# Gated delta-rule block, one core: fewer extra products on TensorE in the last twelve chunks, and a stretched finish for tiles 9 to 14

## The chip, the cores and the metric

The kernel runs on one core of a Trainium2 chip. The metric is the device time of one execution in microseconds (us), from the runtime's clock; the profile of one execution gives, beside it, the span from the first to the last instruction. Engines by their short names: PE is TensorE (PEld its weight loads), DVE is VectorE, ACT is ScalarE, POOL is GpSimd, SP is SyncE, which here only issues DMA transfers. Each engine works through its own list of instructions in order; between engines only semaphores order the work.

## What is computed

One transformer-like block over 2048 tokens of width 128: a gated delta-rule attention (8 heads, keys of 128, values of 32) whose state is carried from token to token, a residual with layer norm, a three-layer network with weights of plus and minus one, again a residual with layer norm.

```python
q = l2norm(silu(conv4(x @ Wq))); k = l2norm(silu(conv4(x @ Wk))); v = silu(conv4(x @ Wv))
# per token and head
state = a * (state - b * (state @ k) k^T) + b * v k^T
o     = state @ q
out   = o * rsqrt(mean(o*o) + 1e-5) * o_norm_w * silu(x @ Wg)
x = layernorm(x + out @ Wo)
h = 2 * relu(s0 * concat(x, -x) @ sign(k0)); h = 2 * relu(s1 * h @ sign(k1)); y = s2 * h @ sign(k2)
x = layernorm(x + y)
```

## The kernel before

The 2048 tokens are 32 chunks of 64; two chunks make a tile of 128 (16 tiles), four chunks a batch of 256 (8 batches), eight chunks a group (4 groups). The recurrence over tokens is written in chunk form: inside a chunk a small triangular system is solved with an inverse that is made ahead for a whole group, and only the state goes from chunk to chunk.

The order of all work is written out by hand in `order` (line 95). Every step is put at a time on an artificial clock on which a chunk takes PHASE = 15 units. `program` (212) sorts the steps for each engine by that time plus an offset in LATER (66), so an engine's list is a fixed sequence; the artificial times have no other effect. The steps that matter here:

- A chunk, in CHUNK (91): `solve` on PE (line 1306), ACT copies the solution (756), `state` on PE (1318), DVE adds the decayed state (1023), `read` on PE for the next chunk (1287), on DVE its scaling and the next right-hand side (1002, 1008), `readq` (1295), `outs` (1328), `o` on DVE (1036). Besides `keys` (1277 on PE, 994 on DVE).
- The finish of a tile, in FINISH (89), ten steps over 25.5 units, that start one chunk after the tile's second chunk: `rms` (DVE 1045 to 1052; on SP the load of the residual), `gated` (ACT 760 to 765, DVE 1059 and 1061), `turn_o` (PE 1337, ACT 772), `mix` (PE 1345, DVE 1072 and the statistics 1064 and 1066), `ln1` (ACT 778 to 782, DVE 1081), `split` (PE 1351, ACT 789, DVE 1088), `up` (PE 1360, ACT 796, DVE 1095), `mid` (PE 1370, ACT 803, DVE 1095), `down` (PE 1379, DVE 1101 and statistics), `ln2` (ACT 807 to 811, DVE 1113; on SP the store). `gated`, `ln1` and `ln2` each begin on ACT with an explicit load of the table for logarithm and exponential.
- Once per batch `gate` (PE 1226, ACT 708 with its own table, POOL 609): in chunks 20, 24 and 28 of the part in question.
- Once per group the inversion, 30 steps of two DVE operations each (972, 975), for the last group in chunks 20 to 22, followed by DMA transfers of its blocks (505, 514). Then for each tile `turn` (DVE 984), `cross1` (PE 1260, ACT 740) and `cross2` (PE 1270, ACT 747), from which the tile's solves take their matrices: for the last group in chunks 23 to 26.
- `project`, the projections of a batch (1180), which are PE's largest work and end in chunk 19.

From chunk 20 on, where no projections are left, PE has extra products: a `fill` step (line 1200) multiplies four times 128x128 by 128x256 (line 1205) into a projection bank that nobody reads. FILL_CHUNK (58) gives ten artificial times in each of the last 12 chunks, FILL_TAIL (59) the number of such steps spread over 28 units behind the last chunk, while tile 15 is finished: 120 + 24 = 144 steps, 576 products.

The tile `x1` holds the input of both layer norms of a tile (x3 is another name for it), and `mv` and `rstd` serve both too; the semaphore `fin_done` counts the tiles whose last step on DVE (`ln2`) is done.

Of the kernel before, what the change touches and what calls it, by code (L numbers as in the profile page):

```python
# [45 lines left out]
TPG = 4  # L46
# [8 lines left out]
PARTS = ((0, 0), (0, 1), (1, 0))  # L55
SLOTS = 7
PHASE = 15.0
FILL_CHUNK = (0.3, 0.6, 1.5, 4.3, 4.6, 5.2, 10.5, 11.5, 12.5, 13.5)
FILL_TAIL = 24
HEADS = (0, 4, 1, 5, 2, 6, 3, 7)  # L60
NSTEP = len(HEADS) + 1
LN_EXP = "natural_log_exp_and_others"
# [32 lines left out]
def order(groups):  # L95

    batches = groups * TPG // TPB
    out = []

    def put(t, name, s, i):  # L100

        out.append((t, name, s, i))

    def project(t, b, span):

        step = span / NSTEP
        for pos in range(NSTEP):
            put(t + step * pos, "begin", b, pos)
            put(t + step * (pos + 0.5), "proj", b, pos)
            if pos % 2 and pos < NSTEP:  # L110
                put(t + step * (pos + 1) + 2.5, "norm2", b, pos // 2)
        put(t + span - 0.5, "logs", b, 0)
        put(t + span + 3.5, "cneg", b, 0)

    def relate(t, s, j):

        put(t, "decay", s, j)
        put(t + 4.0, "scores", s, 2 * j)
        put(t + 5.0, "scores", s, 2 * j + 1)

    def invert(t, s, span):

        for i in range(1, B - 1):
            put(t + span * (i - 1) / (B - 2), "invert", s, i)
        put(t + span, "blocks", s, 0)

    def cross(t, s, j):

        put(t, "turn", s, j)
        put(t + 1.2, "cross1", s, j)  # L130
        put(t + 3.2, "cross2", s, j)

    def finish(t, s, j, scale=1.0):

        for name, at in FINISH:
            put(t + at * scale, name, s, j)

    for p in range(NSTEP // 2):
        for b in range(2):
            for k in range(2):  # L140
                t = -170.0 + 3.1 * (4 * p + 2 * b + k)
                put(t, "begin", b, 2 * p + k)
                put(t + 1.5, "proj", b, 2 * p + k)
            put(t + 6.0, "norm2", b, p)
    for b in range(2):
        put(-120.4 + 3.1 * b, "begin", b, NSTEP - 1)
        put(-118.9 + 3.1 * b, "proj", b, NSTEP - 1)
        put(-114.0 + 3.5 * b, "logs", b, 0)
        put(-110.5 + 3.5 * b, "cneg", b, 0)
        put(-106.0 + b, "vals", b, 0)  # L150
    put(-114.5, "cum", 0, 0)
    for j in range(TPG):
        relate(-109.0 + 3.0 * j, 0, j)
    put(-92.0, "units", 0, 0)
    project(-112.0, 2, 60.0)
    invert(-85.0, 0, 26.0)
    for j in range(TPG):
        put(-58.0 + 0.1 * j, "block", 0, j)
    for hh in range(2):
        put(-56.0 + hh, "keys", 0, hh)  # L160
    for k, name in enumerate(("read", "readq", "gpq")):
        put(-54.0 + k, name, 0, 0)
    cross(-20.0, 0, 0)

    for s in range(groups):
        more = s + 1 < groups
        for c in range(CPG):
            t = PHASE * (CPG * s + c)
            j, odd = c // 2, c % 2
            for name, ahead, at in CHUNK:  # L170
                g = CPG * s + c + ahead
                if g < CPG * groups:
                    put(t + at, name, g // CPG, g % CPG)
            if j + 1 < TPG:
                put(t + 6.0, "keys", s, 2 * j + 2 + odd)
            elif more:
                put(t + 6.0, "keys", s + 1, odd)
            if c + 1 < TPG:
                cross(t + 9.0, s, c + 1)
            if c % CPB == 0:  # L180
                put(t + 3.0, "gate", 2 * s + c // CPB, 0)
            if c % 2 and (more or c + 1 < CPG):
                finish(t + PHASE, s, j)
        t = PHASE * CPG * s
        if more:
            relate(t + PHASE * 1 + 4, s + 1, 0)
            relate(t + PHASE * 2 + 1, s + 1, 1)
            relate(t + PHASE * 3 + 3.5, s + 1, 2)
            relate(t + PHASE * 3 + 7.5, s + 1, 3)
            put(t + PHASE * 3 + 15, "units", s + 1, 0)  # L190
            invert(t + PHASE * 4 + 9, s + 1, 33.0)
            for j in range(TPG - 1):
                put(t + PHASE * 7 + 1 + 0.1 * j, "block", s + 1, j)
            cross(t + PHASE * 7 + 9, s + 1, 0)
            put(t + PHASE * 8 - 0.1, "block", s + 1, TPG - 1)
            put(t + PHASE * 3 + 11, "vals", 2 * s + 2, 0)
            put(t + PHASE * 7 + 4, "vals", 2 * s + 3, 0)
    for b in range(3, batches):
        project(PHASE * (4 * b - 13), b, PHASE * 4)
    end = PHASE * CPG * groups  # L200
    finish(end + 2, groups - 1, TPG - 1)
    n = 0
    for c in range(CPB * batches - 12, CPB * batches):
        for at in FILL_CHUNK:
            put(PHASE * c + at, "fill", n, 0)
            n += 1
    for k in range(FILL_TAIL):
        put(end + k * 28.0 / FILL_TAIL, "fill", n + k, 0)
    return out
# [7 lines left out]
def post_ln_block(nc, x, Wq, Wk, Wv, Wa, Wb, Wg, Wo, A_log, dt_bias, conv_q, conv_k, conv_v, o_norm_w,  # L217
# [10 lines left out]
    HH = H // 2  # L228

    steps = order(NG)  # L230
    on_pe = program(steps, "pe")

    ring_use, proj_use, pair_use, logs_before = {}, {}, {}, {}
    for st in on_pe:
        name, s, i = st
# [10 lines left out]
    with ExitStack() as ctx:  # L246
# [3 lines left out]
        def sem(name):  # L250
            return ctx.enter_context(nc.semaphore(name))
# [146 lines left out]
        y_step, y_ln, y_rstd, fin_done = sem("y_step"), sem("y_ln"), sem("y_rstd"), sem("fin_done")  # L398
# [34 lines left out]
        def wait_ring(eng, step):  # L433

            eng.wait_ge(ring_done, ring_use[step] + 1)
            return ring_bank[ring_use[step] % 3]
# [391 lines left out]
        def _(dve):  # L828
# [234 lines left out]
            def layer_stats(src, step_sem, base):  # L1063
                vec.bn_stats(stats[:, :], src).then_inc(step_sem, 1)
                dve.wait_ge(step_sem, base + 2)
                vec.bn_aggr(mv[:, :], stats[:, :]).then_inc(step_sem, 1)

            def mix(s, j):
                tile = TPG * s + j
                ps = wait_ring(dve, ("mix", s, j))  # L1070
                dve.wait_ge(xres_in[tile % 2], 16 * (tile // 2 + 1))
                vec.tensor_tensor(x1[:, :], ps[:, 0:P], xres[:, tile % 2, :], ALU.add
                                             ).then_inc(ln_step, 1)
                dve.wait_ge(ln_step, 3 * tile + 1)
                layer_stats(x1[:, :], ln_step, 3 * tile)
# [31 lines left out]
            def ln2(s, j):  # L1107
# [3 lines left out]
                if tile >= 2:  # L1111
# [3 lines left out]

            do = {"decay": decay, "scores": scores, "invert": invert, "turn": turn, "keys": keys,
                  "read": read, "gpq": gate_read, "state": new_state, "o": outputs, "rms": rms, "gated": gated, "mix": mix,
                  "ln1": ln1, "split": split, "down": down, "ln2": ln2}
            for name, s, i in program(steps, "dve"):
# [306 lines left out]
```

## Time and profile before

| | us |
|---|---|
| runs, median of 2 (lowest to highest) | 682.1 (680.78 to 683.41) |
| the profiled execution, its own time | 686.21 |
| its span, first to last instruction | 684.4 |
| PE, DVE, ACT, POOL busy in the span | 604.9, 348.4, 303.0, 150.7 |
| mean granted TensorE clock (share of full speed) | 0.924 |

How to read the profile: a view of groups of instructions by line gives how often one ran, its busy time and its mean; the view of busy time by stretch gives for each window the busy time of each engine, the granted TensorE clock as a share of 2.4 GHz (only 1.00 and 0.50 occur at any moment; a window between shows a mixture), the DMA engines' share and GB/s; the timeline lists merged instructions in order of time, with the idle time just before them and what ended it in brackets; the chain of waits follows the work that ended last back from the end, at each step to what released it. A PE product's duration contains its way through the array, so consecutive products overlap; what a series costs is read from start to start.

### The profile page before, as it was taken

The page shows a single profiled execution, that of the slowest core. Times are in us where ns is not written, and L with a number is a line of the kernel's source. Part 1 is how long each engine was busy: PE and PEld are TensorE (multiplying, and loading weights), DVE is VectorE, ACT ScalarE, POOL GpSimd, SP SyncE. Part 2 cuts the span into 40 slices and gives each one's busy share as a digit, 9 for nine tenths or more (in the row PEclk, how much of TensorE's full clock was granted, in tenths as well). Part 3 has the DMA queues.
Part 4 walks back from the last instruction along what each step waited for, and adds up shares of the span by engine and source line. Part 5 has one row for each costly group of instructions (what it writes and reads, how often), then busy time and mean ns, then how long its engine had stood idle before and what let it go on. Part 6 is the DMA issues. An engine that isn't in the chain of part 4 may idle for free.

```text
span 684.4 us, 21539 instructions
## 1 busy us (share of the span) xinstructions
PE 604.9 (88%) x9350; PEld 512.9 (75%) x9350; DVE 348.4 (51%) x885; ACT 303.0 (44%) x531; POOL 150.7 (22%) x169
## 2 busy tenths in 40 slices
PE   4689989926989999899999998999899699999997
PEld 4568877725877888678788877787778588788886
DVE  0785414590144568643445596334357954434442
ACT  3333264112245654654566536546524325334343
POOL 1066634301321322023213211232121001001000
PEclk8599999976999999999999999999789889789999
DMA  5810001102000010210000102100001020000000
GB/s 175 241 36 1 3 1 26 39 22 42 2 13 11 13 45 10 45 29 2 17 12 14 45 9 47 26 3 17 10 13 45 9 57 17 10 2 10 10 10 6
DMA packets 49039, 19.58 MB, mean 29 GB/s; under 512 B 38064, under 2 KB 45488, under 8 KB 48944
## 3 DMA queue, kind: packets, MB, share of 16 engines
q1 hardware_dynamic: 48944, 18.20, 11.2%
q8 instruction: 74, 1.21, 0.7%
q14 instruction: 21, 0.17, 0.1%
HBM read 12.94 MB, written 5.24 MB: 27 GB/s over the span
## 4 chain that ended last, share of the span: by engine, by line
PE 69%; DVE 14%; issue 7%; ACT 3%; DMA 3%; SPq 2%; POOL 1%; DVEq 0%; POOLq 0%
PE bank L1180 20%; PE bank L1205 8%; PE bank L1370 5%; PE recur_ps L1318 4%; DVE prod L972 4%; PE bank L1215 4%; DVE unit L975 3%; PE bank L1250 3%; PE recur_ps L1306 2%; PE bank L1251 2%; PE bank L1241 2%; PE bank L1277 2%; PE recur_ps L1328 2%; PE recur_ps L1295 2%; PE recur_ps L1287 2%
## 5 line engine op out<-in xcount | busy, mean ns | idle before, releaser
L1180 PE MATMUL bank<-x,w_taps 128*128 128x256 f16 x1728 | 218.7, 282 | 6.5 <-DVE w_taps L887 5.9
L1180 PEld LDWEIGHTS bank<-x,w_taps 128*128 128x128 f16 x1728 | 165.6, 100 | 38.9 <-issue 9.9
L603 POOL TENSOR_TENSOR sq<-kq 128x512 f32<-128x512 f32 x64 | 68.3, 1068 | 307.0 <-ACT kq L702 301.2
L1205 PE MATMUL bank<-x,w_taps 128*128 128x256 f16 x576 | 78.4, 286 | 0.0
L702 ACT ACTIVATE kq<-bank 128x512 f32<-128x512 f32 x64 | 38.2, 597 | 82.7 <-PE bank L1180 82.5
L1205 PEld LDWEIGHTS bank<-x,w_taps 128*128 128x128 f16 x576 | 54.7, 102 | 9.7
L975 DVE TENSOR_TENSOR unit<-unit,prod 128x30 f32<-128x30 f32 (+14 forms) x120 | 45.3, 378 | 4.1
L994 DVE TENSOR_TENSOR keyd<-bank,dend 128x512 f32<-128x512 f32 x32 | 22.0, 690 | 48.1 <-PE bank L1277 48.0
L972 DVE TENSOR_TENSOR prod<-unit 128x30 f32<-128x30 f32 (+14 forms) x120 | 43.4, 362 | 2.3
L633 POOL TENSOR_TENSOR state_g<-state,decay_end 128x256 f32<-128x256 f32 x32 | 20.3, 635 | 99.0 <-DVE state L1023 99.0
L1095 DVE SCALAR_TENSOR_TENSOR h<-bank,h 128x512 f16<-128x512 f32 x32 | 22.0, 687 | 36.9 <-ACT h L796 31.5
L1215 PEld LDWEIGHTS bank<-ones,sq 128*64 128x64 f32 x1024 | 32.9, 139 | 9.6 <-issue 4.9
L702 ACT ACT_TABLE_LOAD x31 | 39.8, 1283 | 0.6
L1215 PE MATMUL bank<-ones,sq 128*64 128x1 f32 x1024 | 35.4, 199 | 4.8 <-POOL sq L603 4.8
L1250 PE MATMUL bank<-kq 128*64 128x64 f32 x512 | 35.3, 234 | 3.8 <-DVE dec L944 2.3
L1318 PEld LDWEIGHTS recur_ps<-sol,keyd 64*128 64x128 f32 x512 | 32.7, 196 | 7.6 <-issue 6.9
L1250 PEld LDWEIGHTS bank<-kq 128*64 128x64 f32 x512 | 30.9, 140 | 8.9 <-DVE h L1095 3.0
L1318 PE MATMUL recur_ps<-sol,keyd 64*128 64x32 f32 x512 | 36.3, 283 | 0.0
L1251 PE MATMUL bank<-kq 128*64 128x64 f32 x512 | 34.2, 228 | 0.0
L1061 DVE TENSOR_TENSOR o_t<-o_t,orms 128x256 f32<-128x256 f32 x16 | 8.3, 520 | 49.6 <-ACT orms L765 49.5
L1370 PE MATMUL bank<-h,w 128*128 128x128 f16 x512 | 32.8, 225 | 0.5 <-DVE h L1095 0.3
L1023 DVE TENSOR_TENSOR state<-recur_ps,state_g 128x256 f32<-128x256 f32 x32 | 13.6, 424 | 37.9 <-PE recur_ps L1318 37.3
(150 smaller groups left out, 959.2 us busy)
## 6 DMA issues: line engine op xcount, KB each, us to landing
kq<-in_L_attn_conv_k SPq DMA_DIRECT2D x8, 256.0 KB, 9.2
kq<-in_L_attn_conv_q SPq DMA_DIRECT2D x8, 256.0 KB, 9.3
scratch<-nmat SPq DMA_DIRECT2D x64, 32.0 KB, 1.7
unit<-scratch SPq DMA_DIRECT2D x4, 512.0 KB, 3.2
scratch<-unit SPq DMA_DIRECT2D x16, 128.0 KB, 2.2
umat<-scratch SPq DMA_DIRECT2D x64, 32.0 KB, 2.0
nmat<-in_L_attn_x SPq DMA_DIRECT2D x4, 256.0 KB, 3.4
xres<-in_L_attn_x SPq DMA_DIRECT2D x16, 64.0 KB, 2.0
```

Source lines behind the costliest of these rows:

```text
L603: nc.gpsimd.tensor_tensor(sq[:, pos % 2, :].rearrange("p (n t) -> p n t", t=2 * C), src, src, ALU.mult).then_inc(sq_done, 1)
L702: nc.scalar.activation(batch_of(b, HEADS[pos]), ps, ACT.Silu, scale=1 / W_SCALE).then_inc(silu_done, 1)
L972: vec.tensor_tensor(cut, over(unit[:, 0:i, i], n), unit[:, i, i + 1:B].unsqueeze(1).to_broadcast([P, i, n]), ALU.mult).then_inc(inv_step, 1)
L975: vec.tensor_tensor(unit[:, 0:i, i + 1:B], unit[:, 0:i, i + 1:B], cut, ALU.add).then_inc(inv_step, 1)
L994: vec.tensor_tensor(keyd[:, tile % 2, HH * hh:HH * hh + HH, :], ps[:, :].rearrange("p (h k) -> p h k", k=P), over(dend[:, s % 2, j, HH * h ...
L1180: last = mm(proj_bank[proj_use[b, pos] % 2][:, slot * BT:(slot + 1) * BT], w_taps[:, 2 * pos + slot, w_part, j, :], x16[:, x_part, b * BT ...
L1205: mm(proj_bank[n % 2][:, 0:BT], w_taps[:, 0, 0, k, :], x16[:, 0, k:BT + k], start=(k == 0), stop=(k == 3))
L1215: last = mm(norm_of(b)[side(hh), col:col + 1], sq[:, hh, (2 * n + w) * C:(2 * n + w + 1) * C], ones[:, :], start=True, stop=True)
L1250: mm(dst[:, 0:C], k_cols, k_cols, start=True, stop=True)
L1251: last = mm(dst[:, C:2 * C], k_cols, q_cols, start=True, stop=True)
L1318: last = mm(state_ps[:, hh, h * VD:(h + 1) * VD], keyd[side(hh), c // 2 % 2, HH * a + h, :], sol[side(hh), h * VD:(h + 1) * VD], start=Tru ...
L1370: last = mm(ps[:, cols], w1[:, k, cols], h1[:, part, k * P:(k + 1) * P], start=(k == 0 and part == 0), stop=(k == 3 and part == 1))
```

## The change

Three things. FILL_CHUNK has three times instead of ten, and FILL_TAIL is 10 instead of 24, so 36 + 10 = 46 extra steps are left of 144 (184 products of 576). The FINISH steps of a tile are put 1.35 times as far apart where the tile's number is 9 or more; the call for tile 15 (line 201) has no factor, so it is tiles 9 to 14. As the lists of PE, ACT, DVE and SP are sorted by these times, the order on each of them changes from chunk 20 on. And DVE waits in `mix` until the tile before has passed `ln2`.

```diff
-FILL_CHUNK = (0.3, 0.6, 1.5, 4.3, 4.6, 5.2, 10.5, 11.5, 12.5, 13.5)
-FILL_TAIL = 24
+FILL_CHUNK = (0.3, 4.3, 11.5)
+FILL_TAIL = 10
...
             if c % 2 and (more or c + 1 < CPG):
-                finish(t + PHASE, s, j)
+                finish(t + PHASE, s, j, 1.0 if TPG * s + j < TPG * groups - 7 else 1.35)
...
                 dve.wait_ge(xres_in[tile % 2], 16 * (tile // 2 + 1))
+                if tile >= 1:
+                    dve.wait_ge(fin_done, tile)
                 vec.tensor_tensor(x1[:, :], ps[:, 0:P], xres[:, tile % 2, :], ALU.add
```

The order on PE of a pair of chunks (28 and 29), by the sort keys; F is an extra step:

```
before: solve28 F F F gate7 state28 F F F turn_o13 keys30 read29 mix13 outs28 readq29 F F F F split13
        solve29 F F up13 F state29 F mid13 F F keys31 read30 down13 outs29 readq30 F F F F
after:  solve28 F down12 gate7 state28 F keys30 read29 turn_o13 outs28 readq29 mix13 F
        solve29 F split13 state29 F keys31 up13 read30 outs29 readq30 mid13 F
```

## Rows read from the trace of the kernel before

**Rows 1.** The page: busy us, share, instructions by engine; PEclk in 40 slices.

```profile
PE 604.9 (88%) x9350; PEld 512.9 (75%) x9350; DVE 348.4 (51%) x885; ACT 303.0 (44%) x531; POOL 150.7 (22%) x169
...
PEclk8599999976999999999999999999789889789999
```

**Rows 2.** The chain of waits from 512.4 to 684.4 us, shares by line.

```profile
by line: PE bank L1205 33.6%; PE bank L1370 7.4%; PE recur_ps L1318 6.4%; issue 5.7%; PE recur_ps L1306 3.7%; DVE prod L972 2.6%; PE recur_ps L1328 2.6%; PE bank L1277 2.6%; DVE h L1095 2.5%; PE recur_ps L1295 2.3%; DMA unit<-scratch 2.1%; 
```

**Rows 3.** Busy time by stretch; columns: PE, PEld, DVE, ACT, POOL, PEclk, DMA, GB/s.

```profile
512.40:568.50 56.10, 48.37 (x699) 41.06 (x699) 41.54 (x126) 18.91 (x36) 3.77 (x5) 0.91 0.16 37
520.00:552.00 32.00, 25.36 (x331) 21.38 (x328) 28.71 (x92) 8.27 (x17) 1.30 (x2) 0.86 0.02 5
568.50:596.50 28.00, 26.71 (x456) 22.32 (x455) 11.65 (x32) 12.65 (x25) 2.46 (x3) 0.90 0.06 13
596.50:623.90 27.40, 26.11 (x370) 21.80 (x369) 9.99 (x28) 9.26 (x19) 1.23 (x2) 0.85 0.01 2
623.90:646.30 22.40, 21.52 (x328) 18.76 (x327) 9.92 (x29) 9.65 (x17) 2.46 (x3) 1.00 0.03 8
646.30:684.40 38.10, 33.13 (x415) 28.68 (x414) 13.33 (x38) 14.97 (x28) 0.62 (x1) 0.99 0.04 10
488.70:502.40 13.70, 11.59 (x119) 10.05 (x117) 1.78 (x6) 5.88 (x12) 1.04 (x1) 0.50 0.00 1
543.30:553.60 10.30, 8.24 (x71) 6.75 (x72) 8.15 (x29) 2.16 (x4) 0.62 (x1) 0.50 0.06 14
591.10:604.80 13.70, 13.70 (x138) 10.15 (x137) 3.46 (x11) 4.07 (x10) 0.62 (x1) 0.50 0.04 12
```

**Rows 4.** Timeline of PE: start, us, line, names, count, idle time before it.

```profile
545.36 0.66 PE L1337 MATMUL bank<-ident,o_t 128*128 128x128 f32 x2 [4.76 <-DVE o_t L1061]
...
571.33 1.08 PE L1318 MATMUL recur_ps<-sol,keyd 64*128 64x32 f32 x16
...
576.82 0.69 PE L1260 MATMUL bank<-t,nmat 32*32 32x32 f32 x32
...
623.85 0.66 PE L1306 MATMUL recur_ps<-rhs,umat 64*64 64x32 f32 x16
...
638.02 1.95 PE L1370 MATMUL bank<-h,w 128*128 128x128 f16 x32
...
642.75 0.61 PE L1379 MATMUL bank<-w,h 128*128 128x128 f16 x8 [0.88 <-DVE h L1095]
...
663.94 5.00 PE L1205 MATMUL bank<-x,w_taps 128*128 128x256 f16 x44
668.77 0.38 PE L1337 MATMUL bank<-ident,o_t 128*128 128x128 f32 x2
```

**Rows 5.** Timeline of PE at the lower clock.

```profile
497.73 3.57 PE L1370 MATMUL bank<-h,w 128*128 128x128 f16 x32
...
597.53 2.74 PE L1205 MATMUL bank<-x,w_taps 128*128 128x256 f16 x12
```

**Rows 6.** Timeline of ACT in chunks 24 and 25.

```profile
571.37 1.28 ACT L708 ACT_TABLE_LOAD   x1
572.66 0.60 ACT L708 ACTIVATE gate<-bank 128x512 f32<-128x512 f32 x1
...
577.43 0.29 ACT L780 ACTIVATE rstd<-mv,eps 128x1 f32<-128x1 f32 x1 [1.66 <-DVE mv L1066]
...
579.62 0.76 ACT L747 ACTIVATE umat<-bank 32x256 f32<-32x256 f32 x2 [0.87 <-PE bank L1270]
```

**Rows 7.** Timeline of DVE: `fin`, keys, turn, the first operation of `rms`.

```profile
566.05 0.35 DVE L1113 TENSOR_SCALAR fin<-x,mv,rstd 128x128 f32<-128x128 f32 x1
...
574.52 0.69 DVE L994 TENSOR_TENSOR keyd<-bank,dend 128x512 f32<-128x512 f32 x1 [1.64 <-PE bank L1277]
...
575.65 0.87 DVE L984 STREAM_TRANSPOSE t<-umat 32x256 f32<-32x256 f32 x2
...
623.12 0.42 DVE L1045 TENSOR_TENSOR o_t<-o_t,inv_q 128x256 f32<-128x256 f32 x1
```

## What the change will do: the prediction

> **What bounds the kernel now.** Read the page first [rows 1]: TensorE (PE) is busy for 88% of the span and no other engine for more than 51%, so the question is which of PE's work stands on the path. The chain of waits over the stretch that the change touches answers it [rows 2]: from 512.4 us, where the solve of chunk 20 begins, to the end at 684.4, 33.6% of the chain is line 1205, the extra products, whose result nobody reads. That is 0.336 x 172.0 = 57.8 us. Then read the busy time by stretch [rows 3], cut where the solves of chunks 20, 24, 26, 28 and 30 begin. Two things are to be seen. From 520 to 552, where the inversion runs, VectorE (DVE) is busy for 28.71 of 32 us, so there DVE is the bound; in the later stretches PE is busy for 95 to 97% (26.71 of 28.0, 26.11 of 27.4, 21.52 of 22.4). And the granted clock is not 1.00 everywhere: three stretches of 13.7, 10.3 and 13.7 us ran at 0.50, the lower of the two levels (1.2 instead of 2.4 GHz), and in two of them the extra products were already there. One extra step (four products) costs 0.44 us at full clock (eleven of them from 663.94 to 668.77) [rows 4] and 2.74 / 3 = 0.91 at half clock [rows 5].
>
> **What is removed.** FILL_CHUNK loses 7 of 10 steps in each of 12 chunks, FILL_TAIL 14 of 24: 98 of 144 steps, at 0.44 us 43 us of PE time, nearly all of it on the chain. 28 fall in chunks 20 to 23, 14 each in the pairs 24/25, 26/27 and 28/29, 28 in 30/31 with the tail. What comes back is in the waits that PE then meets, since every engine works its list in order and the removed products covered latencies.
>
> **What is moved.** The steps of tiles 9 to 14 stand 1.35 times as far apart (15's call has no factor, so it is six tiles). PE, ScalarE (ACT), DVE and SP change their order; GpSimd's list holds no such step. Good for PE: `down` of a tile used to stand close behind its `mid` and PE idled 0.88 us for the hidden rows [rows 4]; it now stands behind the next solve and two extra steps (1.5 us), about what the copies need. Bad: three head-of-line waits.
>
> First, in chunks 24 and 26 ACT's copy of `cross2` (0.76 us) now stands ahead of `ln1`'s table load (sort keys 372.9 and 374.2 in chunk 24; before, `ln1` came first at 370.5). Behind the second cross product ACT therefore still does copy 0.76, table load 1.28, Ln and Exp (at most 0.29 each, together 0.5), and DVE the normalised rows, 0.35 as for `fin` [rows 6, 7]: 2.9 us, while PE has only a solve (0.6) and one extra step (0.44) before `split` [rows 4]. With the hops between engines PE waits about 2.1 us, and the state product queued behind `split`, so the whole recurrence, waits with it.
>
> Second, in a pair with a gate (chunks 20, 24, 28) the last normalisation of the tile before stands on ACT behind the gate, and on DVE its `fin` ahead of `keys`, `read` and `turn`: table 1.28, gate 0.60, table 1.28, Ln and Exp 0.50, then fin 0.35, keys 0.69, read 0.5 (what lies between the rows of keys and turn), turn 0.87 [rows 6, 7], together 6.1 us from the gating on before the first cross product of chunk 24 can start. PE's own list from the state product of this chunk to that cross product took 5.5 us before (571.33 to 576.82) [rows 4], less two extra steps and the `mix` that moves behind it 4.0. With hops 2.4 us of waiting.
>
> Third, in any pair the state's addition on DVE stands behind rms (three operations of 0.42), `down` (three of at most 0.35) and gating (two of 0.42) [rows 7], 3 us, less some 2 that PE has to do: read waits 1.0 us, `mid` 0.3 and `split`, with nothing but a solve and an extra step ahead of it, 0.5: 1.8 in a plain pair, 1.3 where the first wait takes `split`'s place.
>
> The added wait of DVE on fin_done, 15 times: `mix` of a tile stands on DVE's list behind `ln2` of the tile before in either order, so it is over when it is reached; what could wait behind it is the rest of DVE's list. I take 0; the upper bound is the 0.29 of the shortest operation shown here [rows 6] each, 4.4 us, hidden but for the tail's one. SP: the load of tile 10's residual now stands ahead of the store of tile 9 and block 15 ahead of store 10; loads move earlier, and no store but the last is on the chain. 0.
>
> **The sum, at full clock.** Each stretch is its time, less extra steps, less old waits, less what its low clock cost, plus new waits.
>
> - Chunks 20 to 23 (56.1 us): DVE's list decides; PE idles 4.76 us for DVE even now [rows 4]. DVE's work up to the inversion's end differs by one `mix` only. Bounds: -3.3 (all of DVE's idle time from 520 to 552 vanishes) and +7 (PE at half clock from 551 to 566, where its list is then the longest). I take -1.
> - Pair 24/25 (28.0): the last 5.4 us are at half clock and would be 2.7. Old waits are what PE's busy time leaves, 1.3. New: 2.1, 2.4 and 1.3 of the three above, and 0.8 where turn 14 now stands behind the hidden rows of `up` (half of its 0.87 and the 0.76 of the copy behind it; between none and all). 28.0 - 2.7 - 6.2 - 1.3 + 6.6 = 24.4: -3.6.
> - Pair 26/27 (27.4): 8.3 us at half clock, so -4.1; -6.2; -1.3; new waits 2.1 + 1.3 and 0.8 each for turn 15 and for ACT's copy of `cross2` 14, which stands ahead of the hidden rows of `mid`: 5.0. 20.8: -6.6.
> - Pair 28/29 (22.4): -6.2 - 0.9 + 2.3 (the third wait and 0.5 for the gate, which delays `ln1`) = 17.6: -4.8.
> - Chunks 30, 31 and tail (38.1): between 0 and the 12.4 us of all 28 steps. In the tail the last tile's own chain of ACT and DVE steps stands; of the tail's 24 extra steps, 10.6 us, some two thirds only cover it (an estimate: rms to gating 3 us, `ln1` 2, the copies of the hidden rows 2), the rest goes. In chunks 30 and 31 the third wait and the earlier place of `outs` and `down` give up most of what the extra steps free. -3.3.
>
> Together -19.3 us.
>
> **The clock.** The low stretch from 591.1 begins behind PE's 0.88 us wait and small products [rows 4], that from 543.3 behind its 4.76 us wait. The new waits of 2.4, 2.1 and 2.1 us are longer than the first, with fewer extra products around them. So I expect one low stretch in 24/25 of about 10 us, one in 26/27 of 6 to 8, at even odds one in 28/29. Low stretches end when dense products come: `mid` ran at half clock (3.57 instead of 1.95 us) from 497.73, and the clock was back at 502.4 [rows 3, 5]. Half of a low stretch in which PE is the bound is lost: 4.5 + 3 + 1.5 + 0.5 = 9.5 us; bounds 0 and 47 (rival (c)).
>
> The Trainium skill, TensorE: Matmul & The Clock Gate, section "HAM oscillation — how this bites in real kernels", describes a kernel whose bursts of products are parted by waits and which starts every burst at the lower clock. By that rule each pair here would run mostly low, which is rival (c), 698 instead of 672; the three low stretches of the trace agree in kind, but each ended within 14 us.
>
> So -19.3 + 9.5 = -9.8 us. The profiled execution took 686.2 us (span 684.4), 4.1 above the median 682.1 of the runs shown; on its scale I expect 676, on the median's **672 us**, its own range 667 to 678.
>
> **The rivals.** (a) *The clock holds at 1.00.* Then -19.3: 663. For it: from 623.9 on the clock stayed at 1.00 and 0.99 [rows 3] although PE waited 0.88 us at `down` [rows 4]; against: there were 20 extra steps a pair, and now 6.
> (b) *The extra products covered waits anyway*, so PE now idles where it multiplied: about 682. For it: the tail and the inversion, where this is partly so; against: PE's 95% and more in the pairs, which cover far more than the waits that I can name.
> (c) *The end on the other side: the clock stays low.* PE's busy time in the four last stretches [rows 3], taken to full clock and less the removed steps, is 17.8, 15.8, 15.3 and 20.7 us; at half clock twice that, with PE's 5.0 us of idle time kept in the last: 35.6, 31.6, 30.6 and 46.4 against 28.0, 27.4, 22.4 and 38.1, together +28 us instead of -19.3: 710 at the extreme. It decides once more than 41% of the last 116 us are low (19.3 / 47.3), 13.7 us of them now, and is slower by 2% from 70%: I write 698, for three quarters. Against it: `mid`, 32 dense products a pair, ended the low stretch at 502.4.
>
> **How the numbers follow.** Forecast 0.52, (a) 0.29, (b) 0.11, (c) 0.08. About 2%, 13.6 us, is what a measurement of this kernel tells from no change. Faster than 668.5: all of (a) and the low edge of the forecast, 0.34; slower than 695.7: (c), 0.08; between, 0.58. The range 660 to 684 leaves out (c), the outer edges of (a) and half of (b), some 0.19.
>
> **What the profile after would show.** Line 1205 with 184 products instead of 576. Right: a PE wait of about 2 us before `split` (line 1351) in chunks 25 and 27, released by DVE's xn, and one before the first cross product (line 1260) of chunk 24; `down` (1379) with hardly a wait; low clock behind those waits, ended by `mid`; the inversion's end near 552. Wrong: if PEclk is full from 570 on, the clock's term is void and (a) holds; if it is low over most, (c); if PE's waits in the pairs add to 6 us and more at full clock, (b); if chunk 24 begins after 572, the first stretch was mis-sized.

## The result, and the profile after

The changed kernel takes 686.49 us (median; 681.42 to 693.64) where the kernel before takes 683.25 (677.21 to 687.71) beside it: a ratio of 1.0048, 95% interval 1.0026 to 1.0070. Forecast was 672 with a range of 660 to 684. The profiled execution took 687.03 us, span 685.3, against 686.21 and 684.4. The ratios leave out executions more than 1.5% slower than the fastest of their kernel, among them seven of 12 of e13, six of 12 of e9, three of nine of e11 and the profiled ones of e4 and e11, whose profiles are not used; so the medians of e9 and e13 over all runs stand above their ratios.

In the code after, what stood from line 1072 on stands two lines further down: the extra products are at 1207, the solve at 1308, the state product at 1320, `cross1` at 1262, `split` at 1353, `mid` at 1372, `down` at 1381. First the page, against [rows 1]: PE's busy time and instructions, PEclk in 40 slices, and the extra products (here with busy us and mean ns).

```profile
PE 589.7 (86%) x8958; PEld 500.0 (73%) x8958; DVE 349.9 (51%) x885; ACT 302.7 (44%) x531; POOL 150.3 (22%) x169
...
PEclk9999999967989999899999998999987655557969
...
L1207 PE MATMUL bank<-x,w_taps 128*128 128x256 f16 x184 | 34.9, 328 | 0.0
```

The 392 products are gone, and PE is busy for only 15.2 us less, where 98 steps at 0.44 us would be 43: the sevens, sixes and fives of PEclk, in slices 31 to 37, say why. Busy time by stretch, cut at the solves of chunks 20, 24, 26, 28, 30 as in [rows 3] (columns as there; PEclk is the last but two), and then the three long low stretches:

```profile
510.80:567.60 56.80, 45.19 (x583) 38.77 (x578) 39.78 (x118) 16.49 (x33) 3.74 (x5) 0.70 0.17 38
567.60:600.20 32.60, 30.84 (x399) 26.16 (x399) 11.76 (x32) 11.83 (x23) 2.46 (x3) 0.53 0.02 6
600.20:627.50 27.30, 24.50 (x320) 20.48 (x313) 10.89 (x30) 10.17 (x22) 1.23 (x2) 0.62 0.02 6
627.50:645.30 17.80, 15.91 (x273) 13.44 (x271) 9.70 (x28) 9.47 (x18) 2.46 (x3) 1.00 0.03 9
645.30:685.30 40.00, 28.25 (x311) 22.86 (x310) 15.36 (x44) 16.93 (x32) 0.62 (x1) 0.83 0.03 8
568.90:599.70 30.80, 29.14 (x352) 24.77 (x353) 11.09 (x32) 10.76 (x21) 2.46 (x3) 0.50 0.02 6
603.20:623.60 20.40, 19.12 (x217) 15.88 (x215) 7.78 (x23) 7.14 (x17) 1.23 (x2) 0.50 0.03 8
650.90:664.60 13.70, 13.12 (x129) 11.08 (x126) 3.31 (x11) 3.07 (x7) 0.00 (x0) 0.50 0.04 11
```

Pair 28/29, at full clock throughout, went from 22.5 to 17.8 us; the other pairs gained nothing, 28.0 to 32.6 and 27.3 to 27.3. From chunk 24 on the clock is low for 65.1 us of 117.7, against 14.8 of 115.9 before. The timeline of PE shows where that begins and ends (start, us, line, names, count, idle time before it and its releaser):

```profile
567.65 0.66 PE L1308 MATMUL recur_ps<-rhs,umat 64*64 64x32 f32 x16 [0.95 <-ACT umat L747]
569.07 1.01 PE L1381 MATMUL bank<-w,h 128*128 128x128 f16 x8 [0.22 <-DVE h L1097]
...
578.72 1.06 PE L1262 MATMUL bank<-t,nmat 32*32 32x32 f32 x32
...
586.03 0.45 PE L1353 MATMUL bank<-ident,xn 128*128 128x128 f32 x1 [1.28 <-DVE xn L1083]
...
595.19 3.59 PE L1372 MATMUL bank<-h,w 128*128 128x128 f16 x32
600.26 0.66 PE L1308 MATMUL recur_ps<-rhs,umat 64*64 64x32 f32 x16
...
602.70 0.61 PE L1381 MATMUL bank<-w,h 128*128 128x128 f16 x8 [1.24 <-DVE h L1097]
...
622.73 1.07 PE L1289 MATMUL recur_ps<-state,kq 128*64 128x32 f32 x16
623.73 0.66 PE L1330 MATMUL recur_ps<-sol,amat 64*64 64x32 f32 x16
...
625.25 1.95 PE L1372 MATMUL bank<-h,w 128*128 128x128 f16 x32 [0.28 <-DVE h L1097]
```

The clock falls at 569.0, 1.4 us into chunk 24, behind a wait of 0.95 us at its solve, and comes back at 599.8, behind `mid` of chunk 25, 32 products at half clock. It falls again at 603.2, behind the 1.24 us wait at `down`, 2.9 us into chunk 26, and is back at 623.7, between two series of the recurrence (1.07 us for 16 products, then 0.66) and 1.6 us before `mid` of chunk 27 begins. The forecast had one low stretch of about 10 us in 24/25 and one of 6 to 8 in 26/27.

### The profile page after: what moved, and what is told of

Its sections match the earlier page's. It is cut to its first block, busy times and chain, and to the rows that moved or that the text cites. A ratio compares the mean times of both kernels' runs of the same rounds, so it can differ in the third digit from the quotient of the medians.

```text
span 685.3 us, 20755 instructions
## 1 busy us (share of the span) xinstructions
PE 589.7 (86%) x8958; PEld 500.0 (73%) x8958; DVE 349.9 (51%) x885; ACT 302.7 (44%) x531; POOL 150.3 (22%) x169
## 4 chain that ended last, share of the span: by engine, by line
PE 64%; DVE 16%; issue 8%; ACT 5%; DMA 3%; POOL 2%; SPq 2%; DVEq 0%; POOLq 0%; ACTq 0%
PE bank L1182 20%; PE bank L1372 5%; PE recur_ps L1320 5%; DVE prod L972 4%; PE bank L1217 4%; DVE unit L975 3%; PE bank L1252 3%; PE recur_ps L1289 3%; PE bank L1243 2%; PE bank L1279 2%; PE recur_ps L1330 2%; PE recur_ps L1297 2%; PE bank L1253 2%; PE bank L1207 2%; PE bank L1262 2%
## 5 line engine op out<-in xcount | busy, mean ns | idle before, releaser
L1182 PE MATMUL bank<-x,w_taps 128*128 128x256 f16 x1728 | 216.4, 280 | 7.3 <-DVE w_taps L887 5.9
L1182 PEld LDWEIGHTS bank<-x,w_taps 128*128 128x128 f16 x1728 | 164.6, 99 | 38.6 <-issue 10.0
L1097 DVE SCALAR_TENSOR_TENSOR h<-bank,h 128x512 f16<-128x512 f32 x32 | 22.0, 687 | 47.3 <-ACT h L803 24.2
L1320 PEld LDWEIGHTS recur_ps<-sol,keyd 64*128 64x128 f32 x512 | 37.5, 221 | 7.3 <-issue 6.1
L1372 PE MATMUL bank<-h,w 128*128 128x128 f16 x512 | 39.0, 246 | 3.5 <-DVE h L1097 3.4
L1320 PE MATMUL recur_ps<-sol,keyd 64*128 64x32 f32 x512 | 41.2, 306 | 0.0
L702 ACT ACT_TABLE_LOAD x31 | 39.8, 1283 | 0.6
L1372 PEld LDWEIGHTS bank<-h,w 128*128 128x128 f16 x512 | 36.3, 112 | 4.7 <-issue 4.1
L1217 PE MATMUL bank<-ones,sq 128*64 128x1 f32 x1024 | 35.9, 199 | 4.0 <-POOL sq L603 4.0
L1252 PE MATMUL bank<-kq 128*64 128x64 f32 x512 | 33.9, 229 | 3.8 <-DVE dec L944 2.3
L1252 PEld LDWEIGHTS bank<-kq 128*64 128x64 f32 x512 | 29.7, 136 | 8.9 <-DVE h L1097 2.9
L1207 PE MATMUL bank<-x,w_taps 128*128 128x256 f16 x184 | 34.9, 328 | 0.0
L1253 PE MATMUL bank<-kq 128*64 128x64 f32 x512 | 32.7, 222 | 0.0
L1253 PEld LDWEIGHTS bank<-kq 128*64 128x64 f32 x512 | 29.8, 138 | 0.0
```

The source lines that it names most:

```text
L702: nc.scalar.activation(batch_of(b, HEADS[pos]), ps, ACT.Silu, scale=1 / W_SCALE).then_inc(silu_done, 1)
L1182: last = mm(proj_bank[proj_use[b, pos] % 2][:, slot * BT:(slot + 1) * BT], w_taps[:, 2 * pos + slot, w_part, j, :], x16[:, x_part, b * BT ...
L1207: mm(proj_bank[n % 2][:, 0:BT], w_taps[:, 0, 0, k, :], x16[:, 0, k:BT + k], start=(k == 0), stop=(k == 3))
L1217: last = mm(norm_of(b)[side(hh), col:col + 1], sq[:, hh, (2 * n + w) * C:(2 * n + w + 1) * C], ones[:, :], start=True, stop=True)
L1252: mm(dst[:, 0:C], k_cols, k_cols, start=True, stop=True)
L1253: last = mm(dst[:, C:2 * C], k_cols, q_cols, start=True, stop=True)
```

## The experiments

For each profile: the lengths of the five stretches (20 to 23, 24/25, 26/27, 28/29, 30 to the end), and the low time from chunk 24 on, both in us from the record of solves and of granted clock. "Clock" is the median granted clock of the runs that the ratio uses (0.94 to 0.95 before, 0.890 after).

| kernel | ratio to before, 95% | median of all runs, us | clock | stretches | low |
|---|---|---|---|---|---|
| before | 1 | 683.25 | 0.94 | 56.2 28.0 27.3 22.5 38.1 | 14.8 |
| after | 1.0048 (1.0026 to 1.0070) | 686.49 | 0.890 | 56.8 32.6 27.3 17.8 40.0 | 65.1 |
| e1 few products, old order | 0.9921 (0.9885 to 0.9958) | 677.34 | 0.901 | 59.9 24.9 21.1 17.9 36.3 | 25.1 |
| e2 all products, new order | 0.9945 (0.9921 to 0.9969) | 678.29 | 0.949 | 57.2 26.7 22.5 21.4 38.7 | 0.0 |
| e7 short tail alone | 0.9985 (0.9953 to 1.0016) | 681.60 | 0.941 | 56.1 28.0 27.3 22.5 37.2 | 13.9 |
| e5 after, `ln1` first | 1.0078 (1.0051 to 1.0104) | 687.52 | 0.890 | 56.8 32.6 27.3 17.8 40.0 | 65.2 |
| e3 six a chunk | 0.9860 (0.9827 to 0.9893) | 672.73 | 0.928 | 53.5 30.0 22.7 18.6 35.6 | 17.1 |
| e11 eight a chunk | 0.9866 (0.9827 to 0.9906) | 674.26 | 0.946 | | |
| e12 six, ten in 24 to 27 | 0.9848 (0.9807 to 0.9888) | 670.57 | 0.945 | 55.2 28.3 22.5 18.6 35.8 | 4.4 |
| e6 six a chunk, old order | 0.9920 (0.9887 to 0.9952) | 676.20 | 0.933 | 59.7 27.5 20.7 19.6 35.9 | 11.6 |
| e8 six a chunk, `ln1` first | 0.9944 (0.9911 to 0.9978) | 679.35 | 0.919 | 53.7 33.2 24.1 18.6 35.6 | 28.2 |
| e4 steps in the waits | 0.9886 (0.9844 to 0.9929) | 673.39 | 0.921 | | |
| e9 +18, odd, behind `mid` | 1.0055 (1.0010 to 1.0100) | 690.11 | 0.904 | 57.8 32.0 26.8 20.4 35.1 | 39.8 |
| e10 +18, odd, spread | 1.0039 (1.0005 to 1.0073) | 685.09 | 0.902 | 56.3 28.6 25.6 20.5 39.5 | 40.6 |
| e13 +18, odd, before `split` | 0.9916 (0.9861 to 0.9971) | 682.31 | 0.913 | 56.0 27.0 26.2 17.8 39.1 | 33.9 |
| e14 +18, even, before `down` | 0.9925 (0.9891 to 0.9959) | 677.84 | 0.914 | 55.9 29.2 24.3 17.8 36.4 | 27.9 |
| e15 +18, even, spread | 0.9893 (0.9844 to 0.9943) | 675.97 | 0.923 | 53.8 29.3 27.0 18.0 36.3 | 27.4 |
| e16 the 36, all in even | 0.9946 (0.9917 to 0.9975) | 677.78 | 0.904 | 56.2 29.5 24.3 20.4 37.6 | 41.5 |
| e17 the 36, all in odd | 1.0044 (1.0014 to 1.0075) | 685.60 | 0.893 | 57.4 30.0 26.1 18.6 40.9 | 53.3 |

One profile is one execution: up to chunk 19, where the instructions of these kernels are the same, the low time differs too. The low times are read beside the clock column for that reason. The wait added on `fin_done` stands in every kernel below but e7.

**Each part alone (e1, e2, e7).** e1 takes the fewer products and the old order, e2 all products and the new order, e7 only the short tail.

```diff
# e1: after with
-                finish(t + PHASE, s, j, 1.0 if TPG * s + j < TPG * groups - 7 else 1.35)
+                finish(t + PHASE, s, j)
# e2: after with
+FILL_CHUNK = (0.3, 0.6, 1.5, 4.3, 4.6, 5.2, 10.5, 11.5, 12.5, 13.5)
+FILL_TAIL = 24
# e7: before with
+FILL_TAIL = 10
```

> The change without the stretch: three extra steps a chunk and ten in the tail, but the finish steps at their old distances (factor 1.0). Theory 'clock': the removed products are worth about 19 us at full clock, and low clock gives that back; with three steps a chunk it is low here too, so granted clock from chunk 24 on is 0.6 to 0.8 and the ratio to before is 0.985 to 1.01. Theory 'order': the waits that the factor 1.35 makes eat the gain; without them the ratio is 0.975 or less and PE shows no wait of 1.2 us and more before line 1353.

> The stretch alone: all ten extra steps a chunk and 24 in the tail, factor 1.35. Theory 'clock': with all products the granted clock from chunk 24 on is 0.93 or more, and the waits before line 1353 are covered by the extra steps that stand there; ratio 0.99 to 1.005. Theory 'order': the new waits come on top of all the products; ratio 1.015 or more.

> The kernel before with FILL_TAIL = 10 alone. Of the 14 removed steps, 6.2 us, some two thirds only cover the last tile's own chain of ACT and DVE steps: forecast 2 to 4 us less, ratio 0.994 to 0.997. Were all of them on the path, 0.991; if the clock falls in the tail, 1.0.

Neither part is slow: 0.8% and 0.55% faster, and together 0.5% slower. So the loss is in the combination. e1's ratio is within what theory 'clock' said, but its clock from chunk 24 on is not: 25.1 us low of 100.2, a mean of 0.87 where 0.6 to 0.8 was expected. e2 met 'clock' in both. The windows of e2 (its pairs 24/25, 26/27, 28/29 and the rest) show the new order at full clock, with every extra product still there:

```profile
569.50:596.20 26.70, 24.39 (x456) 21.09 (x455) 11.62 (x32) 12.57 (x25) 2.46 (x3) 1.00 0.03 7
596.20:618.70 22.50, 22.18 (x369) 19.25 (x367) 11.28 (x31) 9.86 (x20) 1.24 (x2) 1.00 0.03 8
618.70:640.10 21.40, 21.40 (x329) 18.83 (x327) 10.07 (x29) 9.65 (x17) 2.46 (x3) 1.00 0.03 8
640.10:678.90 38.80, 33.78 (x424) 29.04 (x422) 15.45 (x44) 16.76 (x31) 0.62 (x1) 1.00 0.03 8
```

Against these, the change has 14 steps less a pair and still runs 24/25 in 32.6 instead of 26.7 us and 26/27 in 27.3 instead of 22.5; only in 28/29, at 1.00 in both, does it win (17.8 against 21.4). The tail alone is worth 0.9 us in the profile, and 0.15% with an interval that holds 1: of its 14 removed steps, 6.2 us at 0.44, most only covered the last tile's chain. 2 to 4 us had been expected.

**The first wait moved (e5, e8).** `ln1` of tiles 9 to 14 goes 3.6 units earlier on ACT, ahead of the cross products' copies. e8 is the same with six steps a chunk.

```diff
# in program, for act
+        return t - 3.6 if engine == "act" and name == "ln1" and 9 <= TPG * s + j < 15 else t
```

> The changed kernel, with ACT's ln1 of tiles 9 to 14 back ahead of the copies of cross1 and cross2 on ACT's list: one wait undone, no product more or less. If that wait (1.28 us of idle PE before split in chunks 25 and 27, with the clock low) starts or prolongs the low stretches, the idle time falls under 0.5 us, the low clock in chunks 24 to 27 falls from 51 us to 30 or less and the ratio to before is 0.985 to 0.998. If the number of products alone sets the clock, low time stays about 50 us and the ratio is 1.0 to 1.005.

> Six extra steps a chunk with ln1 ahead of the crosses on ACT, in the new order: both remedies. If the low clock behind the waits is what cost the change its gain, this is the fastest: low time in chunks 24 to the end under 15 us, ratio 0.975 to 0.985. If the two remedies do the same, it is no better than six a chunk alone, 0.986.

Nothing is gained. The wait before `split` becomes one before `cross2`, since the table load now stands ahead of the copy that `cross2` needs; PE's row in e5:

```profile
584.77 1.06 PE L1277 MATMUL bank<-umat,z 32*32 32x32 f32 x32 [1.51 <-ACT z L745]
```

1.51 us for 1.28, the same stretches, the same 65 us low. So e5 does not show what the kernel would do without that wait; no run does. With six steps the earlier place costs: 0.9944 against 0.9860, worse than either outcome that had been expected.

**How many steps (e3, e11, e12, e6).** e3 has six steps a chunk instead of three, e11 eight, e12 six but ten in chunks 24 to 27, all in the new order; e6 is e3 in the old order.

```diff
# e3, e6: after with
+FILL_CHUNK = (0.3, 0.6, 4.3, 4.6, 11.5, 12.5)
# e12: also
+        for at in FILL_CHUNK + ((1.5, 5.2, 10.5, 13.5) if 24 <= c < 28 else ()):
# e11: after with
+FILL_CHUNK = (0.3, 0.6, 1.5, 4.3, 4.6, 5.2, 11.5, 12.5)
```

> The changed kernel with six extra steps a chunk instead of three (two at each of its three places), 36 more, 16 us of PE time at full clock. Theory 'clock': the granted clock from chunk 24 on rises from 0.73 to 0.85 or more and the ratio to before is 0.985 to 1.0, faster than the changed kernel in spite of more work. Theory 'order': the waits stay and the work is added; ratio 1.01 to 1.025.

> Six extra steps a chunk and ten in the tail in the old order (factor 1.0). Against six in the new order (0.986) and three in the old (0.992). Theory 'clock': between three and ten a chunk lies a minimum in either order; the ratio is 0.98 to 0.99, granted clock 0.92 or more. Theory 'order': the old order is better by itself, and more products cost their 16 us; ratio 1.0 to 1.01.

> The changed kernel with eight extra steps a chunk, between six (0.9860 of the kernel before) and ten (with the tail of 24: 0.9945). If the time is a sum of two terms, PE's own time for the steps (24 more than with six: 10.6 us, less what covers waits) and half of the low clock (17 us left with six, so at most 8.5 us to win): 673 to 677, low from chunk 24 on 0 to 10 us, 24/25 28, 26/27 23, 28/29 20. If the low clock of a run only depends on how the first stretch falls out and not on the number: low like with six, 677 to 681.

> The changed kernel with six extra steps a chunk, and ten in chunks 24 to 27, where six left 17 us of low clock. If each pair's clock is decided by its own products: 20 to 23 as with six (53.5), 24/25 27, 26/27 22.5 as with ten, 28/29 18.6, the rest 35.6: 157 against 160.4, ratio 0.981 to 0.984, time 669 to 671, low from chunk 24 on under 5 us. If a low stretch that begins in 20 to 23 is carried into 24/25 whatever stands there: 24/25 30 and more, low 13 us, 674 to 677.

More useless products make the kernel faster: e3 is 2% faster than the change although PE has 36 steps more to do. In the new order the time has a minimum between three and ten (e2, whose longer tail is worth 0.9 us by e7), at six to eight; both ends lose, one to the clock, the other to PE's own time. In the old order no gain from three to six shows: 0.9921 (e1) and 0.9920 (e6), where 0.98 to 0.99 was expected for six; its low time fell from 25.1 to 11.6 us without profit. e12 is the lowest of all (670.57 us, 1.5% below before), with e3 and e11 inside its interval. Its pairs came out at 28.3, 22.5 and 18.6 us and its low time at 4.4, where 27, 22.5, 18.6 and under 5 were expected if each pair's clock is decided by its own products.

**Which steps (e4, e9, e10, e13 to e15).** Each adds steps to the change at one kind of place: e9 three in each odd chunk directly behind `mid`; e10 three in each odd chunk, singly between the recurrence's products; e13 three in each odd chunk in the wait before `split`; e14 three in each even chunk in the wait before `down`; e15 the spread of e10 in the even chunks. e4 fills both waits (three before `split`, one before `down`).

```diff
-        for at in FILL_CHUNK:
+        for at in FILL_CHUNK + ((3.5, 3.6, 3.7) if c % 2 else (2.2,)):     # e4
+        for at in FILL_CHUNK + ((11.5, 11.5, 11.5) if c % 2 else ()):      # e9
+        for at in FILL_CHUNK + ((5.5, 7.5, 9.3) if c % 2 else ()):         # e10
+        for at in FILL_CHUNK + ((3.5, 3.6, 3.7) if c % 2 else ()):         # e13
+        for at in FILL_CHUNK + (() if c % 2 else (2.1, 2.2, 2.3)):         # e14
+        for at in FILL_CHUNK + (() if c % 2 else (5.5, 7.5, 9.3)):         # e15
```

> The changed kernel with its 3 extra steps a chunk, and four more in each pair where PE waits in its profile: three ahead of split in odd chunks (PE idle 1.25 to 1.28 us there), one ahead of down in even chunks (0.2 to 1.2 us). Theory 'clock': the idle time is filled with products that cost nothing, the clock from chunk 24 on rises to 0.85 or more; ratio 0.97 to 0.99. Theory 'order': nothing that was on the path has gone; ratio 1.0 to 1.01, as the changed kernel.

> The changed kernel with three extra steps more in each odd chunk, all three directly behind the one that follows mid (or, in chunks with no mid, at the same place of the list); 18 steps in all, 7.9 us at full clock. [...] Theory N (what counts is how many extra products a pair holds, wherever): the same as the spread ones, both near 676, low near 25 us. Theory O (a low stretch begins at the 1.2 us waits before split and down, which these steps do not touch): low as before, 60 us and more, and 688 to 692, since the steps only cost.

> The changed kernel with the same 18 extra steps more, three in each odd chunk, but singly between the recurrence's products: one behind the step at 4.3, one behind up, one between the two products of the outputs; none of them where PE waits for split or down. Theory M (dense run behind mid): low stays at 55 us and more, time 686 to 692. Theory N (number in a pair): low near 25 us, 24/25 about 29, 26/27 about 23, time near 676, no more than 0.3% from the kernel with the three behind mid. Theory O (waits start it): 688 to 692.

> The changed kernel with 18 extra steps more, three in each odd chunk, all in the run of steps just before split, where PE waited 1.28 us in chunks 25 and 27. Theory W (low stretches begin at waits, so steps inside a wait keep the clock up and cost little): the wait before split is gone, low from chunk 24 on 25 to 40 us, 676 to 681. Theory E (a chunk without dense products lets the clock fall, and these are the even ones): like the other two placements in odd chunks, low 40 us, 685 to 690. Theory N (number alone) is already contradicted: it would say the same for all five placements.

> The changed kernel with 18 extra steps more, three in each even chunk, all in the run of steps just before down, where PE waited 1.24 us in chunk 26 and was at half clock from 603.2 on. Theory W: the wait is gone, low 25 to 40 us, 676 to 681. Theory E: the same 676 to 681, since the steps stand in even chunks. If neither holds: 685 to 690.

> The changed kernel with 18 extra steps more, three in each even chunk, singly between the recurrence's products, none of them at the waits before split and down: the same spread as in the odd chunks, only half a pair away. Theory W: they cover no wait, so as in the odd chunks: low 40 us and more, 685 to 690. Theory E: low 20 to 30 us, 676 to 680.

e4, with four steps more a pair, came out as theory 'clock' said (0.9886). All three theories of e9 and e10 missed: number alone (N) said 676 for both, and they took 690 and 685; a longer dense run behind `mid` (M) was not better than the spread; waits alone (O) said that the low time would not move, and it fell to 40 us, without profit: the steps cost about what the clock gave back. Of the second three, e14 and e15 came out as theory E (even chunks) said, and e15 contradicts theory W (waits), since it covers neither wait and is as good. e13 stays unclear: by its ratio it fits W, while its median over all runs, 682.31, stands at that of before beside it (682.98). e4 is e13 with one step more in each even chunk, before `down`, and has a median of 673.39. The even chunks are the place that matters most; that a step inside a wait also costs less is likely, but not separated here.

**The same number, moved (e16, e17).** The change's own 36 steps, all in the even chunks (e16) or all in the odd ones (e17). PE multiplies exactly as much as in the change.

```diff
+FILL_CHUNK = (0.3, 0.6, 4.3, 4.6, 11.5, 12.5)
+        for at in () if c % 2 else FILL_CHUNK:          # e16
+        for at in FILL_CHUNK if c % 2 else ():          # e17
```

> The changed kernel with the same number of extra steps, 36 in 12 chunks, but six in each even chunk and none in an odd one. Theory E (the even chunks, which hold no mid, let the clock fall): low from chunk 24 on 25 to 40 us instead of 65 and 674 to 680, although PE multiplies exactly as much as in the changed kernel. Theory W (low stretches begin at waits): in odd chunks PE now waits longer before split, 2 us and more, low stays near 60 us, 686 and more. If only the number of products counts: 685 to 688, as changed.

> The changed kernel with the same 36 extra steps, six in each odd chunk and none in an even one. Theory E: low 65 us and more from chunk 24 on, 688 to 698, the slowest of all. Theory W: the wait before split is partly filled, that before down longer (2 us): about as changed, 684 to 690. If only the number counts: 685 to 688.

This is the clean comparison: 677.78 and 685.60 us, with intervals that do not touch, at equal work. e16 met theory E's time (674 to 680) and just missed its low time (41.5 for 25 to 40); that alone contradicts "only the number counts" and theory W, which both asked for 685 and more. e17 is no slower than the change, where theory E asked for 688 and more: taking the even chunks' last three steps away did no further harm. Where the long low stretches begin, counted from the solve that starts the chunk, and where they end (from the record of granted clock):

| | 24/25 | 26/27 | 28/29 | 30/31 |
|---|---|---|---|---|
| after | 24 +1.4 to 25 +17.1 | 26 +2.9 to 27 +9.1 | none | 30 +5.6 to 31 +10.4 |
| e17, all in odd | 24 +7.6 to 25 +8.7, 25 +12.2 to 25 +15.6 | 26 +4.9 to 27 +10.3 | none | 30 +4.6 to 31 +13.7 |
| e16, all in even | 24 +8.9 to 25 +15.1 | 27 +2.2 to 27 +12.4 | 29 +4.1 to 29 +10.9 | 31 +4.9 to 31 +8.3 |

All ends stand in the odd chunk, but not all at `mid`: in e16 each lies 2.5 to 4.3 us behind the start of its pair's `mid`, while in the change's 26/27 (`mid` at 27 +10.7) and in e17's 24/25 (first stretch, `mid` at 25 +12.6) and 26/27 (27 +11.6) the clock is back 1.3 to 3.8 us before `mid` starts. The beginnings move: with the steps in the even chunks the clock falls only in the odd one, except in 24/25. The table shows three single executions. In e9 and e13, whose even chunks hold the same list as the change's, the clock falls late in 24/25 as well (24 +9.7 and 24 +8.0), and in e10 it falls at 24 +1.9 and is back at 24 +8.7, in a chunk whose list and waits on PE are those of the change, where it stayed low to 25 +17.1. PE in e10 from the solve of chunk 24:

```profile
566.82 0.66 PE L1308 MATMUL recur_ps<-rhs,umat 64*64 64x32 f32 x16 [0.95 <-ACT umat L747]
...
568.23 0.61 PE L1381 MATMUL bank<-w,h 128*128 128x128 f16 x8 [0.22 <-DVE h L1097]
...
573.87 1.07 PE L1289 MATMUL recur_ps<-state,kq 128*64 128x32 f32 x16
574.87 0.69 PE L1339 MATMUL bank<-ident,o_t 128*128 128x128 f32 x2
575.49 0.67 PE L1330 MATMUL recur_ps<-sol,amat 64*64 64x32 f32 x16
576.09 0.66 PE L1297 MATMUL recur_ps<-state,kq 128*64 128x32 f32 x16
```

So a chunk's own list does not settle when its clock falls or returns. What the comparison of e16 and e17 rests on is the times of 12 executions each, with a median clock of 0.904 and 0.893. Windows of e16 and e17 from chunk 24 on, four each:

```profile
567.00:596.50 29.50, 26.11 (x401) 22.64 (x401) 11.44 (x32) 11.61 (x23) 2.46 (x3) 0.65 0.02 7
596.50:620.80 24.30, 20.60 (x315) 17.91 (x313) 10.70 (x30) 9.90 (x21) 1.23 (x2) 0.79 0.03 7
620.80:641.10 20.30, 18.68 (x272) 16.30 (x271) 9.66 (x28) 9.41 (x17) 2.45 (x3) 0.83 0.03 8
641.10:678.80 37.70, 23.81 (x312) 19.59 (x310) 15.27 (x44) 17.19 (x32) 0.62 (x1) 0.95 0.03 9
```

```profile
569.80:599.70 29.90, 24.95 (x399) 21.23 (x399) 11.44 (x32) 12.00 (x25) 2.46 (x3) 0.71 0.02 7
599.70:625.80 26.10, 23.38 (x314) 19.68 (x313) 10.80 (x31) 10.11 (x21) 1.23 (x2) 0.67 0.03 7
625.80:644.40 18.60, 15.88 (x274) 13.63 (x273) 9.72 (x29) 9.42 (x17) 2.46 (x3) 1.00 0.03 9
644.40:685.30 40.90, 29.40 (x311) 24.36 (x310) 15.25 (x44) 16.52 (x31) 0.62 (x1) 0.77 0.03 8
```

The instructions are the same to within a few lost records; PE's busy time differs by 4.4 us, as a clock that is low for 41.5 and 53.3 us makes it. The largest difference is in the last window, 37.7 against 40.9 us at 0.95 and 0.77; in 28/29, which ran at 1.00 in e17 and at 0.83 in e16, e17 is the shorter (18.6 against 20.4).

## Why the prediction was wrong

**The waits: right in the main.** `down` runs without a wait in 28/29, as forecast; in chunk 26 it waits 1.24 us, where the sum had 0.8 for ACT's copy that stands ahead of the hidden rows. The 0.95 us at the solve of chunk 24, which waits for ACT's copy of the second cross product, stood in no term. The first wait (2.1 us before `split` in chunks 25 and 27) and the second (2.4 us before `cross1` of chunk 24) do not show at that size after the change, because PE at half clock arrives later: 1.28 us and none in the timeline above. Two runs in which the clock was up on arrival show them to a tenth of a us; first `split` of chunk 25 in e10, then `cross1` of chunk 24 in e9:

```profile
582.32 0.40 PE L1353 MATMUL bank<-ident,xn 128*128 128x128 f32 x1 [2.12 <-DVE xn L1083]
```

```profile
576.64 0.87 PE L1262 MATMUL bank<-t,nmat 32*32 32x32 f32 x32 [2.40 <-DVE t L984]
```

The third wait was mis-sized: before `split` in a pair without the first one it measured 1.25 us in 28/29 (released by DVE's xn), where 0.5 stood for it and 0.5 more for the gate; `mid` measured 0.24 for 0.3, and `read`, 1.0 in the sum, did not wait in 28/29 and waited 0.90 in chunk 30. The wait added on `fin_done` costs 0, as taken: DVE's `mix` of the last five tiles waits for PE's product alone (columns: count, busy us and mean ns, idle time before and its releaser).

```profile
L1074 DVE TENSOR_TENSOR x<-bank,xres 128x128 f32<-128x128 f32 x5 | 1.4, 290 | 3.6 <-PE bank L1347 3.6
```

**The sum at full clock: right where it could be seen.** 28/29 was to take 17.6 us and takes 17.8. For the other stretches no run has the change's work at full clock, so 24.4 and 20.8 stay unproven; e1, with low clock of 8.6 and 6.8 us in it, has 24.9 and 21.1 in the old order.

**The clock: this step failed.** It read: one low stretch of about 10 us in 24/25, one of 6 to 8 in 26/27, half of them lost, 9.5 us. Measured: 30.7, 20.5, 0 and 13.9 us, 65.1 in all. The length was what it had wrong, at both ends. The forecast let a low stretch begin behind the waits that it had named, at `cross1` of chunk 24 and at `split`. It begins early in the even chunk (24 +1.4, 26 +2.9, 30 +5.6), behind the solve of chunk 24 that waited 0.95 us, `down` of chunk 26 that waited 1.24, and `read` in chunk 30 that waited 0.90. And the forecast let `mid` end it after some 10 us. `mid` stands in the second half of the odd chunk; the clock came back with it in 25 and 31, and 1.6 us before it in 27. Before, ten extra steps a chunk stood in between; all 36 steps put into the even chunks gain 1% on the change, all put into the odd ones gain nothing (e16, e17). What makes the clock fall at one wait and not at another, and what brings it back, stays open. The 4.7 us of gain in 28/29 that came true stand against 20.1 us lost to the forecast's full-clock sums from chunk 24 on (117.7 less 24.4 + 20.8 + 17.6 + 34.8 = 97.6).

**What low clock costs: also mis-sized, the other way.** "Half of a low stretch is lost" would make 32.6 us of 65.1. It cost about 20.1, 0.31 us for each (an estimate, since it rests on the forecast's full-clock sums), because PE at half clock fills its own waits: the 2.4 us before `cross1` vanished in it. In chunks 20 to 23, where 34.1 us were low instead of 10.2, the stretch grew by 0.6 us only; DVE decides there, as forecast. Rival (c) is the one that came true in kind: its break-even, 41% low, was passed, and its line gives -19.3 + 0.55 x 47.3 = +6.7 us at the measured 55%, where +3.2 was measured between the medians. Its own 698 stood for 75% and was not reached. It had been given 0.08. Rival (b) has a share at the end: from chunk 30 on PE's idle time rose from 5.0 to 11.8 us, where the removed steps had covered waits.

The row that weighed against (c), `mid` ending a low stretch at 502.4 [rows 3, 5], was one of three: the other two low stretches of the kernel before, 543.3 to 553.6 and 591.1 to 604.8, ended with no `mid` in them, and the second held ten extra steps. The Trainium skill, TensorE: Matmul & The Clock Gate, section "HAM oscillation — how this bites in real kernels", tells of a kernel in which each burst of products behind a wait for DMA starts at the lower clock. The traces here differ: the solve behind the 0.95 us wait and `down` behind the 1.24 us wait ran at full clock (0.66 and 0.61 us), and the clock fell behind them. The same section prices low clock at half its time; here about 0.31 of it was lost, by the estimate above.

**The tail: right in kind.** Two thirds of its extra steps were said only to cover its chain; e7 gained 0.9 us of 6.2 removed (one profile, with an interval of the ratio that holds 1), so it was rather six sevenths.

## What to carry to other kernels

Work whose result nobody reads can still earn its time by keeping TensorE's clock up, so its number can have a minimum on the inside (in the new order six to eight steps a chunk, between three and ten), and two changes that each gain can lose together. Such work belongs where the kernel's own products are thin, far from the next long series of dense ones (here the even chunks): moving 36 steps there, with none added, made 1% of the whole time. When a low stretch is costed, look at every low stretch on record and at what stood where each ended, not at the one that fits: of the three here, two had ended without the instruction that was to end the next.

## What the runs showed of the hardware

- A clock that had fallen stayed at 0.50 through a PE that was busy for 29.14 of 30.8 us, with 32- and 64-row fp32 products, the series of `gate` (24 products) and `up` (8) and single extra steps, until `mid` (32). A busy PE was not enough to bring it back there. Elsewhere it came back without `mid`: after 20.5 us in 26/27 of the same execution, and after 6.8 us in chunk 24 of e10, whose list and waits on PE up to there are the same.
- Waits of about 1 us stood ahead of a fall (0.95 us at the solve of chunk 24, 1.24 us at `down` of chunk 26), while the same kernel kept full clock in 28/29 through a wait of 1.25 us before `split` of chunk 29. A wait alone does not decide it; what surrounds it was not isolated further.
- Low clock costs less than half its length where another engine decides: in chunks 20 to 23 the stretch took 53.5 us with 13.7 us low (e3) and 56.8 us with 34.1 us low (the change, which has fewer steps there), 3.3 us for 20.4 us more of it.
